# Attention times values with the exponentials as the stationary operand, and all their low halves subtracted on VectorE

## The edit

In `product` the operands change places: `e` is stationary, 128 queries at a time, and the 74 value columns stream past it, so that a unit has 16 matmuls in place of 4, and the result lies in `pv` with queries on partitions. `merge_head`, ScalarE's `head_out` and their buffers and semaphores go; VectorE's `norm` waits for the product itself. VectorE subtracts all 1024 columns of each unit's low halves. Around it some jobs are moved to other units, the loads of `w1` go from ScalarE's queue to GpSimd's, and the last two heads are scaled on VectorE.

```diff
@@ S_UNITS, unit_jobs
-S_UNITS = (5, 6, 10, 12, 14, 15, 18, 20, 22, 26)
+S_UNITS = (5, 8, 10, 12, 14, 15, 18, 20, 22, 26)
-    turns, chunks, values = (4, 5, 7, 8, 9), (11, 13, 16, 19, 23, 25, 27, 29), (17, 21, 24, 28)
+    turns, chunks, values = (4, 5, 6, 7, 9), (11, 13, 16, 19, 23, 25, 27, 29), (17, 21, 24, 28)
-        put(12, "XT", 1)
-        for n, unit in enumerate((6, 7, 9, 10, 14, 15, 18, 20)):
+        put(13, "XT", 1)
+        for n, unit in enumerate((7, 8, 10, 12, 14, 15, 18, 20)):
             put(unit, "Y", n // 2, n % 2)
-        for t, unit in enumerate((3, 8, 10, 15)):
+        for t, unit in enumerate((3, 8, 12, 15)):
             put(unit, "X", t)
...
@@ GpSimd
-                if unit % 2:
-                    h = unit // 2
-                    pool.wait_ge(ehi_done, b * UN + unit + 1)
-                    pool.tensor_tensor(e_lo[:, 1, T:], e_f[:, 1, T:], f32(e_hi[:, 1, T:]), ALU.subtract
-                                       ).then_inc(elo_pool, 1)
...
@@ ScalarE
-        def head_out(b, h):
-            act.wait_ge(pv_done, b * UN + 2 * h + 4)
-            if not (isinstance(b, int) and b == 0 and h < 2):
-                act.wait_ge(o_full, b * H + h - 1)
-            act.activation(pv_f[:, h % 2, :], pv[h % 2][0:VW, :], ACT.Copy).then_inc(pvf_done, 1)
...
-                if unit % 2 == 0 and unit >= 2:
-                    head_out(b, unit // 2 - 1)
...
@@ VectorE
-            dve.wait_ge(o_full, b * H + h + 1)
+            dve.wait_ge(pv_done, b * UN + 2 * h + 4)
...
-            cols = slice(0, T if parity else 2 * T)
-            dve.tensor_tensor(e_lo[:, parity, cols], e_f[:, parity, cols], f32(e_hi[:, parity, cols]),
+            dve.tensor_tensor(e_lo[:, parity, :], e_f[:, parity, :], f32(e_hi[:, parity, :]),
                               ALU.subtract).then_inc(elo_done, 1)
...
@@ TensorE
-                    if part == 1 and kk == 1 and pair == 1:
-                        pe.wait_ge(elo_pool, b * H + h + 1)
-                    last = pe.matmul(pv[h % 2][0:VW, :], v_sb[:, 2 * pair + kk, h, :],
-                                     e[:, unit % 2, kk * T:(kk + 1) * T],
-                                     start=(pair == 0 and kk == 0 and part == 0),
-                                     stop=(pair == 1 and kk == 1 and part == 1))
+                    for t in range(NT):
+                        at = kk * T + t * P
+                        last = pe.matmul(pv[h % 2][:, MW * t:MW * t + VW], e[:, unit % 2, at:at + P],
+                                         v_sb[:, 2 * pair + kk, h, :],
+                                         start=(pair == 0 and kk == 0 and part == 0 and t == 0),
+                                         stop=(pair == 1 and kk == 1 and part == 1), skip_group_check=True)
             last.then_inc(pv_done, 1)
-
-        def merge_head(b, h):
-
-            pe.wait_ge(pvf_done, b * H + h + 1)
-            for t in range(NT):
-                last = pe.transpose(pv[h % 2][:, MW * t:MW * t + VW], pv_f[:, h % 2, t * P:(t + 1) * P],
-                                    ident[0:VW, 0:VW])
-            last.then_inc(o_full, 1)
...
-                if unit in (0, 2) and kind != "first":
-                    merge_head(b - 1, H - 2 + unit // 2)
-                if unit % 2 == 0 and unit >= 4:
-                    merge_head(b, unit // 2 - 2)
```

More of the change, by code:

```diff
@@ L184 @@
 PIECE_CHUNKS = (1, 5, 9, 13)
-LN_NEXT = {18: (0,), 22: (1,), 25: (2,), 26: (3,)}, {29: (0,), 30: (1, 2), 31: (3,)}
+LN_NEXT = {18: (0,), 22: (1,), 25: (2,), 26: (3,)}, {28: (0,), 30: (1,)}
+LN_LATE = {0: (2,), 2: (3,)}
 class Uses:
@@ L270, in conditioned_block @@
     res_end = lay.at
-    pv_f = lay.tile("pv_f", [VW, 2, T])
+    lay.at += 2 * T * 4
     o_sum = lay.tile("o_sum", [P, NO, NT, HD])
@@ L426, in conditioned_block @@
     elo_done = sem("elo_done")
-    elo_pool = sem("elo_pool")
     pv_done = sem("pv_done")
-    pvf_done = sem("pvf_done")
     attn_done = sem("attn_done")
-    o_full = sem("o_full")
     rden_done = sem("rden_done")
@@ L637, in body @@
             if kind == "last":
+                neg_rows(b, 3)
                 store_res(b - 1, 3)
@@ L640, in body @@
                 load_m2(b)
-                neg_rows(b, 3)
                 sp.wait_ge(sct_full, b * UN + 24 + 1)
@@ L789, in normalise_head, with load_w1, load_w1_tail @@
                                rden[:, h % NO, :, :].to_broadcast([P, NT, HD]), ALU.mult).then_inc(attn_done, 1)
+        def load_w1(k):
+            pool.dma_start(raw_w1[:, k, :], w1[k * P:(k + 1) * P, :]).then_inc(w1_in[k], 16)
+        def load_w1_tail(half):
+            cols = slice(half * E // 2, (half + 1) * E // 2)
+            pool.dma_start(raw_tail[0:TAIL, :], w1[4 * P:D, cols]).then_inc(tail_in[half], 16)
+            pool.dma_start(raw_tail[TAIL:P, :], w1[4 * P:D, cols]).then_inc(tail_in[half], 16)
         def scale_bias(b):
@@ L859, in body @@
                 if kind == "last":
-                    if unit == 22:
+                    if unit == 4:
+                        for i in range(2):
+                            pool.wait_ge(dense_out[i], slot_writes(b, NC - 1 - i) + 16)
+                        pool.wait_ge(mm_full, uses.full(("V", 0, 1, NT - 1)))
+                        load_w1_tail(0)
+                    if unit in (5, 6, 8, 12):
+                        load_w1((5, 6, 8, 12).index(unit))
+                    if unit == 10:
+                        pool.wait_ge(sems_b["w_lo"], 1)
+                        pool.wait_ge(sems_b["w_hi"], 1)
+                        load_w1_tail(1)
+                    if unit == 24:
                         scale_bias(b)
-                    if 23 <= unit < 23 + NT:
-                        t = unit - 23
+                    if 25 <= unit < 25 + NT:
+                        t = unit - 25
                         if t == 0:
@@ L867, in body @@
             if kind == "last":
-                normalise_head(b, H - 2)
-                normalise_head(b, H - 1)
                 for t in range(NT):
@@ L998, in modulate_b @@
             act.activation(z_hi[:, k, :], g_f[:, k % 2, :], ACT.Copy).then_inc(sems_b["zhi_done"], 1)
[L1000 to L1006, removed]
         def piece_high(n):
@@ L1054, in body @@
                         turned_high(job, uses)
-                if unit == 0 and kind != "first":
-                    head_out(b - 1, H - 1)
-                if unit % 2 == 0 and unit >= 2:
-                    head_out(b, unit // 2 - 1)
[L1059 to L1068, removed]
                 if kind == "last" and unit in PIECE_UNITS:
@@ L1072, in body @@
                 return
-            head_out(b, H - 1)
             for k in range(NK):
@@ L1354, in body @@
                 maximum(tiles[:1])
+                if kind == "mid":
+                    for t in LN_LATE.get(unit, ()):
+                        normalise(b + 1, xt, rstd_done, xhat_done, t)
                 if kind != "last" and ln:
@@ L1370, in body, with scale_head @@
                 return
+            def scale_head(h):
+                dve.wait_ge(attn_done, b * H + H - 2)
+                dve.wait_ge(rden_done, b * H + h + 1)
+                dve.wait_ge(o_done, b * H + h + 1)
+                dve.tensor_tensor(attn[:, :, h * HD:(h + 1) * HD], o_sum[:, h % NO, :, :],
+                                  rden[:, h % NO, :, :].to_broadcast([P, NT, HD]), ALU.mult).then_inc(attn_done, 1)
             low_half(b * UN + UN - 1, 1)
             norm(b, H - 2)
+            scale_head(H - 2)
             for k in range(NK):
@@ L1375, in body @@
             norm(b, H - 1)
+            scale_head(H - 1)
             def transposed_low(t):
@@ L1384, in body @@
             transposed_low(1)
-            piece_low(N_W1)
             for t in range(NT):
@@ L1390, in body @@
                     transposed_low(t + 2)
+            piece_low(N_W1)
         body(0, "first")
@@ L1532, in turn_attn, with output @@
             last.then_inc(mm_full, 1)
-        def output(job, uses, hi, lo, hi_tail, lo_tail):
+        def output(job, uses, hi, lo, hi_tail, lo_tail, tail=None):
             half = job[2]
@@ L1545, in output @@
                     n += 1
+            if tail is not None:
+                pe.wait_ge(xl_done, tail)
             pe.matmul(acc, hi_tail, wo_hi[:, 4, cols], start=False, stop=False)
@@ L1728, in body @@
                         t = job[1]
-                        last_x = max(X_ORDER.index(("X", t)), X_ORDER.index(("XT", t // 2)))
-                        pe.wait_ge(xl_done, (b - 1) * len(X_ORDER) + last_x + 1)
-                        output(job, uses, ax_hi, ax_lo, axt_hi[:, t % 2, :], axt_lo[:, t % 2, :])
+                        turned = [(b - 1) * len(X_ORDER) + X_ORDER.index(x) + 1 for x in (("X", t), ("XT", t // 2))]
+                        pe.wait_ge(xl_done, turned[0])
+                        output(job, uses, ax_hi, ax_lo, axt_hi[:, t % 2, :], axt_lo[:, t % 2, :], max(turned))
```

(2 more changed lines are left out.)

## What the kernel has to compute

```python
m0, m1, m2, m3, m4, m5 = jnp.split((silu(c) @ ada_w + ada_b)[:, None, :], 6, axis=-1)
y = layer_norm(x) * (1 + m1) + m0
q, k, v = heads(jnp.split(y @ qkv_w + qkv_b, 3, axis=-1))      # [b, h, t, 36]
attn = softmax(einsum('bhqd,bhkd->bhqk', q, k) / sqrt(36))
x = x + m2 * (merge(einsum('bhqk,bhkd->bhqd', attn, v)) @ out_w + out_b)
y = gelu((layer_norm(x) * (1 + m4) + m3) @ w1 + b1)             # 576 -> 2304
x = x + m5 * (y @ w2 + b2)
```

## Baseline

| | us |
|---|---|
| median of 3 runs | 2172.34 (2169.37 to 2173.28) |
| the profiled execution's own time | 2169.91 |
| its span in the trace | 2168.1 |
| PE busy | 2072.3 (96%) |
| PE weight loads (PEld) busy | 1721.8 (79%) |
| DVE busy | 1114.6 (51%) |
| ACT busy | 1030.6 (48%) |
| POOL busy | 464.8 (21%) |
| between 400 and 600 us: PE, DVE, ACT, POOL busy | 195.84, 155.53, 138.18, 68.66 |

### One profiled run, no edit

One profiled execution on the slowest core, in us unless ns is written; L12 is line 12 of the kernel. 1 busy time (PEld: TensorE's weight loads), 2 busy tenths in 40 slices (PEclk: granted clock), 3 DMA queues, 4 the chain that ended last, 5 costly groups with the idle time before them and its releaser, 6 DMA issues.

```text
span 2168.1 us, 29587 instructions
## 1 busy us (share of the span) xinstructions
PE 2072.3 (96%) x11688; PEld 1721.8 (79%) x11688; DVE 1114.6 (51%) x1951; ACT 1030.6 (48%) x1330; POOL 464.8 (21%) x445
## 2 busy tenths in 40 slices
PE   7899999999999999999986999999999999999998
PEld 4656787787877878778754898989888888989887
DVE  4666777777777777877795232221221312222212
ACT  4465766767667676676676223231322213232311
POOL 3232333233332333323344110101010010101010
PEclk9999999999999999999997999999999999999999
DMA  8453343333443334324522302010010202020100
GB/s 267 131 166 113 107 132 127 110 123 104 131 128 108 121 107 131 128 90 124 204 87 78 131 1 77 1 57 21 11 66 1 77 1 77 1 77 1 55 1 22
DMA packets 106442, 189.55 MB, mean 87 GB/s; under 512 B 23000, under 2 KB 23000, under 8 KB 105792
## 3 DMA queue, kind: packets, MB, share of 16 engines
q1 hardware_dynamic: 102064, 173.77, 25.3%
q0 software_dynamic: 2080, 6.79, 1.1%
q10 hardware_dynamic: 2160, 7.10, 1.0%
HBM read 130.39 MB, written 56.70 MB: 86 GB/s over the span
## 4 chain that ended last, share of the span: by engine, by line
PE 78%; DVE 7%; issue 4%; DMA 4%; ACT 3%; POOL 2%; SPq 1%; ACTq 0%; POOLq 0%; DVEq 0%
PE mm L1482 30%; PE pv L1802 9%; PE pv L1650 7%; PE sct L1805 6%; PE scs L1805 6%; PE mm L1512 4%; PE mm L1544 4%; PE scs L1554 4%; PE sct L1700 3%; DMA ks<-qk_scr 2%; DVE rowneg L1163 2%; DVE e_lo L1320 1%; PE mm L469 1%; PE pv L1660 1%; SPq L508 1%
## 5 line engine op out<-in xcount | busy, mean ns | idle before, releaser
L1163 DVE TENSOR_REDUCE rowneg<-scs 128x1 f32<-128x512 f32 x512 | 346.6, 682 | 221.5 <-PE scs L1554 221.2
L1406 DVE TENSOR_TENSOR h_lo<-g_f,h_hi 128x512 fp32r<-128x512 f32 x144 | 104.5, 726 | 690.3 <-ACT h_hi L1104 690.3
L1101 ACT ACTIVATE g_f<-mm,b_sb 128x512 f32<-128x512 f32 x144 | 99.1, 688 | 671.4 <-PE mm L1482 671.4
L1037 ACT ACTIVATE e_f<-sct 128x1024 f32<-128x1024 f32 x256 | 260.4, 1017 | 125.1 <-PE sct L1700 122.2
L825 POOL TENSOR_TENSOR e_lo<-e_f,e_hi 128x512 fp32r<-128x512 f32 x128 | 169.2, 1322 | 677.4 <-ACT e_hi L1045 677.3
L1482 PE MATMUL mm<-z_hi,w_hi 128*128 128x512 f32 x720 | 285.3, 396 | 2.5 <-DVE z_lo L1313 2.0
L1482 PE MATMUL mm<-z_lo,w_hi 128*128 128x512 f32 x720 | 284.3, 395 | 0.0
L1802 PE MATMUL pv<-w_piece,h_hi 128*128 128x256 f32 x1024 | 278.9, 281 | 0.3 <-DVE h_lo L1406 0.3
L1045 ACT ACTIVATE e_hi<-e_f 128x1024 fp32r<-128x1024 f32 x256 | 270.9, 1058 | 7.1
L1320 DVE TENSOR_TENSOR e_lo<-e_f,e_hi 128x1024 fp32r<-128x1024 f32 (+1 forms) x256 | 257.8, 1007 | 9.3 <-ACT e_hi L1045 9.3
L1554 PE MATMUL scs<-ks,qs 108*128 108x512 f32 x512 | 221.7, 436 | 16.9 <-DVE rowneg L1163 11.8
(11 more groups left out here) (192 smaller groups left out, 4246.6 us busy)
## 6 DMA issues: line engine op xcount, KB each, us to landing
qk_scr<-dense SPq DMA_DIRECT2D x72, 512.0 KB, 3.1
qs<-qk_scr SPq DMA_DIRECT2D x192, 144.0 KB
ks<-qk_scr SPq DMA_DIRECT2D x192, 144.0 KB
xt<-in_x SPq DMA_DIRECT2D x32, 288.0 KB, 4.1
xn<-x SPq DMA_DIRECT2D x32, 288.0 KB, 6.6
xr<-x SPq DMA_DIRECT2D x32, 288.0 KB, 5.8
out_x<-xr SPq DMA_DIRECT2D x32, 288.0 KB, 2.1
res<-in_x SPq DMA_DIRECT2D x28, 288.0 KB, 6.5
```

Of the source, the lines that this page charges most:

```text
L1037: act.activation(e_f[:, unit % 2, :].rearrange("p (k t) -> p k t", k=2), sct[:, :, :], ACT.Exp, scale=SCALE).then_inc(sct_free, 1)
L1163: dve.tensor_reduce(rowneg[:, t, q * HQ + i:q * HQ + i + 1], scs[:, tile % 2, :], AX_X, ALU.max, negate=True).then_inc(scs_free, 1)
L1406: dve.tensor_tensor(h_lo[:, j % 2, :], g_f[:, j % 2, :], f32(h_hi[:, j % 2, :]), ALU.subtract).then_inc(s["h_done"], 1)
```

## Timing with the edit

The edit cost 6.3% of the run time.

| | before | after |
|---|---|---|
| median, us | 2170.86 (2168.07 to 2173.28, 4 runs) | 2307.5 (2302.37 to 2310.15, 4 runs) |
| span in the trace, us | 2168.1 | 2308.0 |
| mean granted TensorE clock | 0.989 | 0.981 |
| PE busy, us | 2072.3 | 2259.1 |
| PE not busy (span less busy), us | 95.8 | 48.9 |

The kernel is slower: the ratio is 1.0627, 95% interval 1.0602 to 1.0652. Of the 140 us between the spans 137 had come up when the feed-forward part made its first `h_hi`, so the loss lies in attention.

A forecast was written before the change was run, and what follows sets the result against it. The prediction took PE, busy for 96% of the span, as the bound: 2172 us plus 220 for load-paced products less 28 for removed transposes gives 2364 us, range 2270 to 2440.

The forecast's parts named there:

- a cost of about 0.8 ns a column: Loads of exponentials in attention's product: 0.76 ns a column from 147 and 188 ns loads, again near 0.85 from load starts.
- 0.112 us for a load with its matmul: In a unit's product: 128-column load sets the spacing, 0.10 to 0.11 us plus overhead; sixteen take 1.79 us, 0.86 more.
- One rival, that short operands stream at a quarter of the pace: In a unit's product: sixteen matmuls take about 2.0 us, kernel near 2420 us; no separate chance given.
- VectorE can carry all low halves: In attention: VectorE, about 78% busy, can take over GpSimd's off-path subtraction, the more so if PE slows; PE gains nothing.
- The sum, 2172 + 220 - 28 = 2364 us: Whole kernel: 256 units add 220 us, removed transposes give back 28 us, so 2364 us, range 2270 to 2440.
- The sign: Whole kernel: slower at chance 0.87, the same 0.04, faster 0.09.
- The work added to PE: In attention on PE: 220 us added by the products over 256 units, less 28 us for transposes removed.
- the four transposes of a head: On PE, for each of 128 heads: 0.22 us from their start to the next matmul's, together 28 us removed.
- the overlap: PE in attention: 96% busy, waiting only 0.7 us for low halves between 400 and 1000 us; added work counted in full.

## Looking back

### Why the kernel became slower, and where the forecast was off

**The cause.** With exponentials as the stationary operand (the swap) each matmul needs a load of 128 float32r columns and streams only 74 columns. The loads, about 0.11 us each, can no longer hide, and 16 of them take 1.70 us a unit where four matmuls of 512 columns took 0.93. With this swap alone, and GpSimd and the order of jobs as before, the kernel took 2320.6 us against 2173.68, 147 us more; with everything changed but the swap it took 2160.0, 14 us less. That the load and not the stream sets the pace was shown from both sides: with 64 columns loaded in place of 128 in 28 of 32 matmuls the spacing fell from 0.111 to 0.059 us and the kernel to 2162.75 us; with 36 columns streamed in place of 74 in 28 of 32 matmuls a unit stayed at 1.70 us, and the kernel took 2315.0. At full clock these runs agree within about a tenth with the Trainium skill, "TensorE: Matmul & The Clock Gate", section "LDWEIGHTS (loading the stationary operand)", which puts a load at the number of its columns over 1.2 in nanoseconds: 107 ns for 128, 53 for 64. At a granted clock of 0.50 the 128-column loads of the changed kernel stood 0.213 us apart, twice as far.

**That it would be slower, and by what.** The forecast took PE as the bound, read a cost of about 0.8 ns a column from how far loads of 74 and 128 columns differ, and expected 0.112 us for a load with its matmul and 1.79 us for the 16 of a unit. It measured 0.111 between pairs in a row, 0.106 in the mean of a unit, since its first load is covered, and 1.70 for the unit. This part held. One rival, that short operands stream at a quarter of the pace, was priced too low: by the forecast's own 0.23 us for 512 columns sixteen matmuls take 2.13 us and not 2.0, and the time would be near 2450 us and not 2420. The run with 36 streamed columns ruled this rival out.

**VectorE can carry all low halves.** It held in steady attention and with the slower TensorE. With all of them on VectorE and the products as before a steady sequence took 134.90 us where it took 135.12, though over the whole span TensorE's waits for low halves rose from 16.4 to 21.1 us. In the changed kernel TensorE waited for low halves for 1.7 us in the whole span, against 13.3 us for VectorE's and 3.1 for GpSimd's before.

**The sum, 2172 + 220 - 28 = 2364 us, was 57 us too high**, inside its range of 2270 to 2440. The sign was right; three terms were off in size or missing. PE's busy time and its gaps make up the span: the first rose by 186.8 us, the second fell by 46.9.

- The work added to PE was some 168 us, not 192: 21.0 us more busy time in each steady sequence, times 8, an estimate for the others. The forecast priced the four transposes of a head at 0.22 us by their own spacing. But the matmul behind them was held too: before, from the transposes' start at 707.13 past one matmul of scores to the next at 707.66 was 0.53 us, and a matmul of scores alone takes 0.23 to 0.24, so a head's transposes cost 0.30 us here. In the mean of a steady sequence they cost 0.24 us and 0.08 for the matmul behind, 41 us in all and not 28. A unit grew by 0.76 us in its product and 0.08 in the scores behind it, 0.84 and not 0.86, which makes 214 us and not 220. These two give 173; the other 5 were not traced.

```profile
707.13 0.42 PE L1660 MATMUL pv<-ident,pv_f 74*128 74x74 f32 x4
707.35 0.47 PE L1554 MATMUL scs<-ks,qs 108*128 108x512 f32 x1
707.66 0.39 PE L1482 MATMUL mm<-y_hi,wqk_hi 128*128 128x512 f32 x1
```

- The step that failed is the overlap: the forecast added the new work in full, since PE waited for low halves for only 0.7 us between 400 and 1000 us. That is one of the waits in a steady stretch; in the same stretch PE waited for others that the forecast left out, these two above all:

```profile
PE mm L1544 <- DVE axt_lo L1185: 5.9, 4, 1.5
PE scs L1554 <- DVE rowneg L1163: 4.3, 4, 1.1
```

PE was not busy for 95.8 us of the span before, and with longer products 47 us of it are gone: 21 in the six full sequences and 27 in the last part of attention. That the swap does this was shown: with the swap alone and nothing else eased PE's gaps fell by 36 us, and with half of the columns loaded, so that TensorE was fast again, they rose from 48.9 to 77.6.

- Against this stands the granted clock, which the forecast left alone. Its mean fell from 0.989 to 0.981 of 2.4 GHz, which is (1 - 0.981) x 2308 = 44 us below full speed where it was 24. It goes with the swap: in the ten executions with exponentials stationary the mean was 0.977 to 0.983, in the twelve with values stationary 0.985 to 0.991. It was at 0.50, the level of 1.2 GHz, from 1280 to 1310 us, where PE was busy throughout.

168 - 47 + 20 gives 141 us, and the spans differ by 139.9. The row that shows the clock is this window of the kernel after (us, then PE's busy time first, and the clock behind the last bracket):

```profile
1280.00:1310.00 30.00, 30.00 (x130) 28.84 (x131) 18.57 (x32) 13.47 (x13) 10.19 (x10) 0.50 0.03 3
```

What the half clock costs is seen in the same products at both levels, in the kernel after, PE:

```profile
1263.01 0.98 PE L1644 MATMUL pv<-v_sb,e_hi 128*128 128x74 f32 x8
1263.82 1.06 PE L1644 MATMUL pv<-v_sb,e_lo 128*128 128x74 f32 x8
1264.72 0.70 PE L1686 MATMUL sct<-qs,ks 110*128 110x512 f32 x2
1265.26 0.62 PE L1548 MATMUL scs<-ks,qs 108*128 108x512 f32 x2
...
1278.63 1.75 PE L1644 MATMUL pv<-v_sb,e_hi 128*128 128x74 f32 x8
1280.19 1.90 PE L1644 MATMUL pv<-v_sb,e_lo 128*128 128x74 f32 x8
1281.90 1.20 PE L1686 MATMUL sct<-qs,ks 110*128 110x512 f32 x2
1282.90 1.76 PE L1644 MATMUL pv<-v_sb,e_hi 128*128 128x74 f32 x8
```

A product and the two scores behind it take 2.25 us at a clock of 1.00 (1263.01 to 1265.26) and 4.27 at 0.50 (1278.63 to 1282.90). So these 30 us hold some 16 us of work at full clock, and about 14 us are lost there. The 20 us of the sum are still a reading of the two means and not an experiment: before, part of the time at a low clock fell into PE's waits and cost little (the clock was 0.54 from 1140 to 1150 us, where PE was busy for 5.15 us), and what the old products would have done to the clock in that stretch was not tried. Why the clock fell is open.

### What to carry to other kernels

Before exchanging the operands of a matmul, count the columns that must be loaded against those that stream: with loads at 0.11 us for 128 float32r columns, fewer than about 256 streamed columns leave the load bare (an estimate from 0.23 us for 512), and here removing a copy, four transposes and another engine's work did not pay for it. When work is added to an engine that is 96% busy, do not add it in full: sum its gaps over the span, for a part of them closes (here 47 of 96 us). A few instructions of another kind cost more than their own spacing if they are too short to cover the load of the next matmul.

### What the runs showed of the hardware that was not expected

- Streams of 36 and of 74 columns cost the same, nothing, behind loads of 128: 1.70 us a unit in both. With loads of 64 columns and 74 streamed ones a pair took 0.059 us, about half, so the streams still hid.
- A stretch of short products also slowed the next matmuls: two scores matmuls behind them took 0.55 us to the next start, where the same took 0.46 before; in busy time all matmuls of that kind grew from 163.0 to 186.7 us.
- The transposes before, which load 128 columns of 74 rows of plain float32 each, had starts only 0.06 us apart, and one such load took 0.14 us, while float32r loads of 128 columns take 0.19 and stand 0.11 apart. Why a load of the transposes is so much shorter was not tried.
- Near the end of attention the granted clock was at half although PE was busy for 30.00 of 30 us from 1280 to 1310 us. In the 30 us ahead of it PE was busy for 10.00, 10.00 and 9.64 of each 10 us, and the clock was 0.70, 1.00 and 0.65. At half clock the loads slowed with the streams: eight pairs with 128 loaded and 74 streamed columns took 1.71 us (1280.19 to 1281.90) where they take 0.89 at full clock. So a fully busy PE does not show that nothing is lost.
